# MLP stage of a fused transformer layer: rotation and back projection as split products

**Profile.** One profiled execution on the slowest core, in us unless ns is written; L12 is line 12 of the kernel. 1 busy time (PEld: TensorE's weight loads), 2 busy tenths in 40 slices (PEclk: granted clock), 3 DMA queues, 4 the chain that ended last, 5 costly groups with the idle time before them and its releaser, 6 DMA issues. The chain is left out here.

```text
span 4003.4 us, 46449 instructions
## 1 busy us (share of the span) xinstructions
PE 3816.8 (95%) x16606; PEld 2390.6 (60%) x16606; DVE 2032.4 (51%) x4278; ACT 1427.0 (36%) x2612; POOL 108.8 (3%) x114
## 2 busy tenths in 40 slices
PE   5799989999999999999999999979969999999998
PEld 2577764555555555555555555437757777777775
DVE  4444438666666666766666676615532122221221
ACT  0111112555555555555555555534411110111111
POOL 0000000000000000000000000000000000000000
PEclk8899987999999999999999999989989999999999
DMA  5233231222112121121212212036654343444342
GB/s 169 86 107 105 93 120 38 65 51 57 40 47 65 44 64 39 47 65 44 65 32 55 63 45 65 4 118 206 214 192 129 124 131 94 131 131 131 91 123 71
DMA packets 237237, 356.35 MB, mean 89 GB/s; under 512 B 117747, under 2 KB 127987, under 8 KB 223382
## 3 DMA queue, kind: packets, MB, share of 16 engines
q1 hardware_dynamic: 236814, 354.24, 29.9%
q10 hardware_dynamic: 264, 0.05, 0.0%
HBM read 243.50 MB, written 109.89 MB: 88 GB/s over the span
## 5 line engine op out<-in xcount | busy, mean ns | idle before, releaser
L1092 DVE TENSOR_REDUCE max_parts<-shared 128x1 f32<-128x512 f32 x2048 | 1253.3, 684 | 562.6 <-PE shared L964 562.6
L898 ACT ACTIVATE probs<-scoresT 128x512 f32<-128x512 f32 x2048 | 1071.2, 609 | 767.6 <-PE scoresT L944 740.2
L956 PE MATMUL av<-probs,v_stat 128*64 128x512 f32 x4096 | 949.2, 600 | 0.0
L944 PE MATMUL scoresT<-q_stack,k_stack 110*128 110x512 f32 x2048 | 759.6, 422 | 2.5 <-ACT probs L898 2.4
L964 PE MATMUL shared<-k_stack,q_stack 108*128 108x512 f32 x2048 | 712.6, 411 | 2.2 <-DVE basis_step L1080 1.9
L944 PEld LDWEIGHTS scoresT<-q_stack,k_stack 110*128 110x128 f32 x2048 | 383.6, 188 | 455.3 <-issue 258.0
L956 PEld LDWEIGHTS av<-probs,v_stat 128*64 128x64 f32 x4096 | 265.5, 136 | 485.6 <-issue 402.5
L1767 DVE CAST hid_hi<-hid 128x512 fp32r<-128x512 f32 x144 | 61.6, 427 | 793.4 <-ACT hid L1619 793.4
L964 PEld LDWEIGHTS shared<-k_stack,q_stack 108*128 108x128 f32 x2048 | 396.9, 194 | 71.8 <-DVE max_parts L1092 24.1
L1734 PE MATMUL acc<-hid_hi,w_ring 128*128 128x512 f32 x1296 | 432.8, 405 | 0.7 <-DMA w_ring<-w_lo_scratch 0.4
L1619 ACT ACTIVATE hid<-hid_ps,b_fc 128x512 f32<-128x512 f32 x144 | 99.3, 690 | 856.3 <-PE hid_ps L1671 856.3
(11 more groups left out here) (247 smaller groups left out, 2738.8 us busy)
## 6 DMA issues: line engine op xcount, KB each, us to landing
w_ring<-w_hi_scratch SPq DMA_DIRECT2D x144, 288.0 KB, 2.7
w_ring<-w_lo_scratch SPq DMA_DIRECT2D x144, 256.0 KB, 3.3
q_stack<-q_hi_scratch SPq DMA_DIRECT2D x64, 288.0 KB
k_stack<-k_hi_scratch SPq DMA_DIRECT2D x64, 288.0 KB
x_blk<-in_x SPq DMA_DIRECT2D x9, 1152.0 KB, 6.9
w_part<-in_L_cond_w_fc SPq DMA_DIRECT2D x32, 324.0 KB, 4.3
w_hi_scratch<-w_part_hi SPq DMA_DIRECT2D x32, 324.0 KB, 5.2
w_lo_scratch<-w_part_lo SPq DMA_DIRECT2D x32, 324.0 KB, 5.1
```

What stands on the lines that cost most here:

```text
L898: act.activation(pr[i % RING][:, x * 512:(x + 1) * 512], sc[(2 * i + x) % SCORES][:, :], ACT.Exp, scale=SCALE).then_inc(exp_done, 1)
L944: pe.matmul(sc[i % SCORES][:, :], k[u][0:STK + 2, m * P:(m + 1) * P], q[u][0:STK + 2, x * 512:(x + 1) * 512], start=True, stop=True).then_ ...
L956: last = pe.matmul(av[x * VW:(x + 1) * VW, :], vst[n % 2][:, m, :], pr[i % RING][:, x * 512:(x + 1) * 512], start=(m == 0), stop=(m == KT ...
L1092: dve.tensor_reduce(mxp[:, qt, kc:kc + 1], bk[:, :], op=ALU.max, axis=AX.X).then_inc(use_free, 1)
```

**Starting point.**

| | before |
|---|---|
| time, median of three runs | 3997.59 us (3993.93 to 4001.57) |
| profiled execution, its own time | 4005.12 us |
| its span | 4003.4 us |
| mean granted TensorE clock, as a share of full speed | 0.972 |
| TensorE matmul busy, share of the span | 3816.8 us, 95% |
| VectorE busy | 2032.4 us, 51% |
| ScalarE busy | 1427.0 us, 36% |
| first and last matmul of the MLP's hidden layer | 2954.3 and 3961.4 us |

**Reference program.**

```python
x = x + gate_a[:, None, :] * _attn(_modulate(_ln(x), shift_a, scale_a), w_qkv, b_qkv, w_proj, b_proj)
h = _modulate(_ln(x), shift_f, scale_f)
h = jax.nn.gelu(h @ w_fc1 + b_fc1, approximate=True) @ w_fc2 + b_fc2
x = x + gate_f[:, None, :] * h
...
U, _ = jnp.linalg.qr(P)
R = _rotation(cond, W, b)          # expm of a skew matrix, 64 x 64 for each batch
z = jnp.einsum('btn,nd->btd', x, U)
z_rot = jnp.einsum('btd,bde->bte', z, R)
x_rot = x + jnp.einsum('btd,nd->btn', z_rot - z, U)
return x_rot
```

**Modification.** The rotation and the back projection, full-precision float32 products before, become split products of float32r matmuls. VectorE splits the residual into high and low parts, one of five chunks a step, each one step ahead of its matmuls. `URI_cur` holds the high part of the matrix beside the low part, so one matmul with 128 output rows does two of the three products; the results of both stay on separate partitions (`rotT` has 128 rows), and the back projection's matrix holds `UT` twice. The two halves of the last 64 features are not folded: ScalarE copies the low half, scaled by the gate, into the free partitions of `residT`, and they are added at the very end when the output is put together. `residT` has one buffer instead of two. The loads of the next block are put at three steps instead of one. The diff, cut to its core:

```diff
-    ROT_AT, ADD_AT, OUT_AT = 1, 3, 9
+    ROT_AT, ADD_AT, OUT_AT, LOAD_HI_AT, LOAD_LO_AT, LOAD_RES_AT = 1, 7, 12, 3, 7, 13
...
-        fold = sb("fold", [P, RD])
-        tail_sum = sb("tail_sum", [P, BLK])
         xh = sb("mlp_x_hi", [P, 2, KC, BLK], F32R)
         xl = sb("mlp_x_lo", [P, 2, KC, BLK], F32R)
-        x3 = sb("residT", [P, 2, KC, BLK])
+        x3 = sb("residT", [P, KC, BLK])
         oT = sb("outT", [P, KC, BLK])
         hb = sb("hid", [P, 2, BLK])
         hh = sb("hid_hi", [P, 2, BLK], F32R)
         hl = sb("hid_lo", [P, 2, BLK], F32R)
         xo = sb("out_tok", [P, TPB, D])
-        wT = sb("rotT", [P, BLK])
-        up = sb("UT_rows", [P, KC * P])
-        uri = sb("URI_cur", [P, KC, RD])
+        x3h = sb("resid_hi", [P, 2, BLK], F32R)
+        x3l = sb("resid_lo", [P, 2, BLK], F32R)
+        wTh, wTl = sb("rotT_hi", [P, BLK], F32R), sb("rotT_lo", [P, BLK], F32R)
+        uph, upl = sb("UT_hi", [P, KC * P], F32R), sb("UT_lo", [P, KC * P], F32R)
+        uri = sb("URI_cur", [P, KC, 2 * RD], F32R)
...
+            load_high(0)
+            load_low(0)
+            sp.dma_start(URI[tail:P, :, full, :], URI[0:tail, :, full, :]).then_inc(s["b1_in"], 16)
+            for r in (0, RD):
+                sp.dma_start(xo[r:r + RD, 0, :], UT[:, 0:D]).then_inc(s["b1_in"], 16)
...
-                    if f == OUT_AT + KC - 1 and nxt:
-
-                        if prev:
-                            s.wait(sp, "o_ready", n * KC)
-                        s.wait(sp, "x2_in", n * 32 + 32)
+                    if f == LOAD_HI_AT and nxt:
                         s.wait(sp, "h_done", n * FT + 1)
-                        load_block(n + 1)
-                        load_residual(n + 1)
+                        load_high(n + 1)
+                    if f == LOAD_LO_AT and nxt:
+                        load_low(n + 1)
+                    if f == LOAD_RES_AT and prev:
+                        s.wait(sp, "o_ready", n * KC)
+                        load_residual(n)
...
+                s.wait(pool, "w_done", n * KC)
+                pool.tensor_copy(gate[:, :], modv[:, b, GATE_F, :])
+                pool.tensor_copy(uri[:, :, 0:RD], URI[:, b, :, :]).then_inc(s["uri_hi"], 1)
+                s.wait(pool, "uri_hi", n + 1)
+                pool.tensor_tensor(uri[:, :, RD:2 * RD], URI[:, b, :, :], uri[:, :, 0:RD].bitcast(F32), ALU.subtract).then_inc(s["cur_ready"], 1)
...
-                if f == ROT_AT:
-                    s.wait(act, "w_done", r + 1)
-                    act.activation(wT[0:RD, :], side[0:RD, :], ACT.Copy).then_inc(s["wT_ready"], 1)
+                if f == ROT_AT + full:
+                    s.wait(act, "w_done", r * KC + KC)
+                    act.activation(wTh[:, :], side[:, :], ACT.Copy).then_inc(s["wT_ready"], 1)
...
+            def low_tail(r):
+
+                s.wait(act, "cur_ready", r + 1)
+                s.wait(act, "y_done", r * FT + FT)
+                act.activation(x3[tail:P, full, :], acc[tail:P, full, :], ACT.Copy, scale=gate[tail:P, full:KC]
+                               ).then_inc(s["tail_ready"], 1)
...
-                if f == 0:
-
-                    s.wait(pe, "xo_ready", r * KC)
-                    s.wait(pe, "copy_ready", r + 1)
-                    pe.matmul(side[0:tail, :], fold[:, :], tail_sum[:, :], start=True, stop=True).then_inc(s["fold_done"], 1)
-                if f == ROT_AT:
-
-                    s.wait(pe, "cur_ready", r + 1)
-                    s.wait(pe, "x3_ready", r * KC + KC)
-                    for c in range(KC):
-                        last = pe.matmul(side[0:RD, :], uri[:, c, :], slot(x3, r, c, P), start=(c == 0), stop=(c == KC - 1))
+                if ROT_AT <= f < ROT_AT + KC:
+
+                    c = f - ROT_AT
+                    if c == 0:
+                        s.wait(pe, "xo_ready", r * KC)
+                        s.wait(pe, "cur_ready", r + 1)
+                    s.wait(pe, "rot_lo", r * KC + c + 1)
+                    passes = ((2 * RD, x3h), (RD, x3l))
+                    for m, x in passes if c < full else passes[::-1]:
+                        last = pe.matmul(side[0:m, :], uri[:, c, 0:m], x[:, c % 2, :], start=(c == 0 and m > RD),
+                                         stop=(c == full and m > RD))
                     last.then_inc(s["w_done"], 1)
                 if ADD_AT <= f < ADD_AT + KC:
 
                     c = f - ADD_AT
                     if c == 0:
-                        s.wait(pe, "wT_ready", r + 1)
+                        s.wait(pe, "wl_ready", r + 1)
                     else:
                         s.wait(pe, "o_ready", r * KC + c)
-                    pe.matmul(side[:, :], up[:, c * P:(c + 1) * P], wT[:, :], start=True, stop=True).then_inc(s["r_done"], 1)
+                    cols = slice(c * P, (c + 1) * P)
+                    pe.matmul(side[:, :], uph[:, cols], wTh[:, :], start=True, stop=False)
+                    pe.matmul(side[:, :], upl[:, cols], wTh[:, :], start=False, stop=False)
+                    pe.matmul(side[:, :], uph[:, cols], wTl[:, :], start=False, stop=True).then_inc(s["r_done"], 1)
...
-                            s.wait(pe, "x3_ready", n * KC - 1)
+                            s.wait(pe, "x3_ready", n * KC)
+                            s.wait(pe, "tail_ready", n)
...
+            s.wait(dve, "b1_in", 64)
+            dve.tensor_copy(uph[:, 0:D], xo[:, 0, :]).then_inc(s["pads_ready"], 1)
+            dve.memset(uph[:, D:KC * P].bitcast(F32), 0.0)
+            dve.memset(upl[:, D:KC * P].bitcast(F32), 0.0)
+            s.wait(dve, "pads_ready", 1)
+            dve.tensor_tensor(upl[:, 0:D], xo[:, 0, :], uph[:, 0:D].bitcast(F32), ALU.subtract).then_inc(s["pads_ready"], 1)
...
-                for c in range(full):
-                    x = slot(x3, n, c, P)
-                    dve.scalar_tensor_tensor(out=x, in0=acc[:, c, :], scalar=gate[:, c:c + 1], in1=x,
+                for c in range(KC):
+                    x = x3[0:rows(c), c, :]
+                    dve.scalar_tensor_tensor(out=x, in0=acc[0:rows(c), c, :], scalar=gate[0:rows(c), c:c + 1], in1=x,
                                              op0=ALU.mult, op1=ALU.add).then_inc(s["x3_ready"], 1)
-                dve.tensor_copy(tail_sum[:, :], acc[:, full, :]).then_inc(s["copy_ready"], 1)
 
             def rear(r, f):
 
-                if f == 0:
-                    s.wait(dve, "fold_done", r + 1)
-                    x = slot(x3, r, full, tail)
-                    dve.scalar_tensor_tensor(out=x, in0=side[0:tail, :], scalar=gate[0:tail, full:KC], in1=x,
-                                             op0=ALU.mult, op1=ALU.add).then_inc(s["x3_ready"], 1)
+                if ROT_AT - 1 <= f < ROT_AT - 1 + KC:
+                    c = f - ROT_AT + 1
+                    if c >= 2:
+                        s.wait(dve, "w_done", r * KC + c - 1)
+                    if c == 0:
+                        s.wait(dve, "x3_ready", r * KC + KC)
+                    if c == full:
+                        s.wait(dve, "tail_ready", r + 1)
+                    dve.tensor_copy(x3h[:, c % 2, :], x3[:, c, :]).then_inc(s["rot_hi"], 1)
+                    s.wait(dve, "rot_hi", r * (KC + 1) + c + 1)
+                    dve.tensor_tensor(x3l[:, c % 2, :], x3[:, c, :], x3h[:, c % 2, :].bitcast(F32), ALU.subtract
+                                      ).then_inc(s["rot_lo"], 1)
+                if f == ADD_AT - 1:
+                    s.wait(dve, "wT_ready", r + 1)
+                    dve.tensor_tensor(wTl[:, :], side[:, :], wTh[:, :].bitcast(F32), ALU.subtract).then_inc(s["wl_ready"], 1)
                 if ADD_AT <= f < ADD_AT + KC:
                     c = f - ADD_AT
-                    k = rows(c)
                     s.wait(dve, "r_done", r * KC + c + 1)
-                    dve.tensor_tensor(oT[0:k, c, :], side[0:k, :], slot(x3, r, c, k), ALU.add).then_inc(s["o_ready"], 1)
+                    dve.tensor_tensor(oT[:, c, :], side[:, :], x3[:, c, :], ALU.add).then_inc(s["o_ready"], 1)
+                if f == OUT_AT + full:
+
+                    s.wait(dve, "t_done", r * KC + KC)
+                    st_out.wait(dve, "out_st", 16 * r)
+                    both = side[:, :].rearrange("p (t c) -> p t c", t=TPB)
+                    dve.tensor_copy(xo[:, :, full * P:D], both[:, :, 0:tail]).then_inc(s["rot_hi"], 1)
+                    s.wait(dve, "rot_hi", r * (KC + 1) + KC + 1)
+                    dve.tensor_tensor(xo[:, :, full * P:D], both[:, :, tail:P], xo[:, :, full * P:D], ALU.add).then_inc(s["xo_ready"], 1)
```

More of the change, by code:

```diff
@@ L1523, in mlp @@
         side = psum("side_ps", [P, BLK])
-        names = ("copy_ready fold_done b1_in x_in x2_in h_done g_ready hh_ready hs_ready y_done x3_ready cur_ready w_done wT_ready "
-                 "r_done o_ready t_done xo_ready pads_ready")
+        names = ("tail_ready b1_in x_in x2_in h_done g_ready hh_ready hs_ready y_done x3_ready uri_hi cur_ready rot_hi rot_lo "
```

(42 more changed lines are left out.)

**Predicted.** TensorE time per block was taken to set the pace from the MLP stage's second block on. Gains of 26 us in overlapped blocks and 1 us at the end, less 3 us at the start, gave 3973.5 us, 8 in 10 between 3964 and 3985.

**After the run.** The kernel needs nearly the same time, 0.43% less.

The changed kernel takes 3982.1 us (median of 10 runs, 3975.71 to 3988.01), the kernel before, run beside it, 3998.49 us (10 runs, 3993.93 to 4004.04). The ratio is 0.9957 with a 95% interval of 0.9947 to 0.9967: 16.4 us, 0.4%, faster. The forecast was 3973.5 us.

The account below looks back on a forecast made before the run.

Parts of the forecast that it names:

- Periods: Seven overlapped blocks of the MLP stage: 3.7 us less TensorE time in each, 26 us gained in all.
- The products: Rotation and back projection in each block: 8.6 us in full precision become 2.3 and 3.5 us split, 2.8 us less.
- The boundary: Between blocks on TensorE: without the fold, accumulation restarts about when the fold did, 0.9 us earlier per block.
- Behind the last block: Unhidden chain at the end: the new rotation, paced by VectorE's five splits, takes about as long; 1 us gained.
- The start: Before the stage's first matmul: three more transfers and two VectorE passes come ahead of it, 3 us lost.
- The named way to a slower kernel: Five rotation steps: VectorE's two passes not hidden, some 48 us lost against 26 gained, ending near 4020 us; slower: 0.04.

**Why the prediction was right, and where its sum was off.**

The main cause of the gain is TensorE time of the two products where blocks overlap. TensorE sets the pace there, and with both products put back to full precision, all else of the change kept, the kernel took 4009.55 us, 11 us more than before, instead of 3982.1. A block's period went from 128.1 us to 124.6 us, and the pieces in the trace account for it: rotation 4.7 to 2.3 us, back projection 4.55 to 3.4 us. The Trainium skill states, on the page "FP8 and Floating Point Precision", section "TensorE Precision Notes", that a true FP32 product takes four passes through the array. The trace comes near that: 0.86 us for one full-precision product of 128x512 is 3.7 times the 0.23 us of one split matmul.

Point by point:

- **Periods: 26 us forecast, 25 measured with the first block, but from other terms.** The products were put at 2.8 us a block and gave 3.5. The full-precision pieces had been priced at 0.43 us an instruction, 4.3 us for the rotation and as much for the back projection. The rotation took 4.44 us and cost the split matmuls on either side another 0.24 us, and each of the back projection's five pieces came to 0.91 us in all, not 0.86. The other term of the periods, the boundary, gave nothing, so that the sum came out right is in part luck: two errors of opposite sign, 0.7 and 0.9 us a block.
- **The boundary: 0.9 us a block forecast, nothing measured.** The step was that the accumulation could start again when the fold used to start, since the fold is gone. It failed because another wait ended as late as the fold: at the start of each block the first loads of second-layer weights are issued only when the last step of the block before is done, and the accumulation needs them. Over seven boundaries it restarted 4.58 us after the first gated sum before and 4.62 us after the change. In the kernel before, the load landed 4.32 to 4.68 us after that sum, so the fold ran in its shadow. With these loads issued early the restart came 3.61 us after the sum, near the 0.9 us earlier that had been forecast, and seven periods were 7.4 us shorter.
- **Behind the last block: 1 us gain forecast, 3.6 us loss measured; 4.6 us of the 6.6 us by which the sum was off.** Up to the end of the rotation the forecast gain came, and more: 12.9 us from the last accumulation before, 10.9 us after. The prediction took TensorE's speed as given and counted nothing for what follows the rotation. In the kernel before, ten full-precision instructions ran back to back there, and the granted clock came back from 0.50 to 1.00 (2.4 GHz) during them; in the changed kernel pairs of short matmuls alternate with VectorE's splits, and the clock stayed at 0.50 (1.2 GHz) to the end. VectorE's split of the rotation's result added 0.7 us ahead of the back projection. The back projection took 12.2 us for 9.5 and the output's groups of transposes 1.13 us each, where all but the last had taken 0.67. With extra matmuls in the gaps the clock held 1.00, and the stretch from last accumulation to last output part took 28.2 us instead of 33.7. The Trainium skill's page "TensorE: Matmul & The Clock Gate", in Part 1, says of TensorE's clock that "the default state is throttled, and activity releases the throttle". The traces agree, with 0.50 in the stretch with gaps and 1.00 in the same stretch when filled.
- **The start: 3 us loss forecast, 3.9 measured.** The first matmul waited for the split UT matrix; with that wait moved off it, it came 13.6 us after the stage's first transfer, against 17.7, and 13.8 in the kernel before.
- **The named way to a slower kernel**, VectorE's two splitting passes not hidden within the five rotation steps (48 us), didn't come true: VectorE's work rose from 26.9 to 33.8 us a period, and over the seven periods the only wait in TensorE's list is that for the weight load, 10.4 us in all. (One pair of passes took 0.44 and 0.70 us, where at most 0.68 us each had been assumed.)

Sum of the terms: 3.9 - 0.5 - 24.4 + 3.6 = -17.4 us in the two profiles, -16.4 us between the medians, -24 us forecast. What stays open is the spreading of the input loads: it was in every changed kernel run here and wasn't tried alone. The products alone make up the 3.5 us by which a period became shorter, to within 0.1 us, so little is left for it.

**What to carry to other kernels.**

Before counting a removed instruction as a gain, look for what else the engine waits for at that place, and when that was issued: here a load issued at the block's end landed as the fold ended (4.58 us after the first gated sum on average) and held the restart there (4.62 us) when the fold was gone. Where a short chain runs alone at the end, price it at the clock that it will itself bring about; here, cut into small pieces with other engines' work between them, it ran at a granted clock of 0.50, and with the gaps filled at 1.00. What saves time where blocks overlap can cost time where a block runs alone: the stretch behind the last block took 38.5 us with split products and 31.9 us with full-precision ones; a kernel with split products in the overlap alone was not tried. Measure what a piece of another kind costs among its neighbours before dealing it out: the full-precision rotation in five pieces took 6.1 us for 4.7 in one, while a piece of the full-precision back projection cost 0.91 us for 0.86.

**What the runs showed of the hardware.**

A full-precision piece of the rotation (64 output rows) between split matmuls cost about 0.2 us beyond its own 1.00 us: the split matmul before it 0.32 us to the piece's start for 0.23, the one after it 0.33 us, and so a rotation in five pieces took 6.1 us and in one 4.7 us. A full-precision piece of the back projection (128 output rows) in the same place cost 0.91 us in all; what makes the difference stays open. In a chain with gaps TensorE's clock was 0.50 for the whole of the last 21.5 us of the changed kernel's work, where the kernel before, after ten full-precision instructions in a row, had 1.00 with gaps of 0.77 us between pieces. Filling the gaps with work that nothing reads made the kernel's end 5.5 us shorter.
